# Score tiles and row scores share one ring of five PSUM banks, and all projections move to even slots behind a values product

## The diff under test

The banks are handed out beforehand by a walk over the slots in PE's order: each score half and each row score half takes the next of five banks, and waits for the reader of what had it five takes earlier, ACT or DVE. The first 24 row score halves keep the three banks they had. The preparation of a late image begins three slots later, which puts the key and query projection in slot 0 and the value projection, now whole, in slot 6 of eight. The output projection moves from slot 7 to slot 6, and the sum with the input and its statistics move one slot earlier too. The max rows' product stays in slot 4.

```diff
-PREP_SLOT = {j: 3 + 8 * (j - EARLY) for j in range(EARLY, N)}
+PREP_SLOT = {j: 6 + 8 * (j - EARLY) for j in range(EARLY, N)}
...
-FIRST_HALF_SLOT = {s + 6: j for j, s in PREP_SLOT.items()}
...
-INVERT_AT, DIVIDE_AT, PROJECT_AT, Y_AT, Y_STATISTICS_AT = (11, 12), 13, 15, 16, 17
+INVERT_AT, DIVIDE_AT, PROJECT_AT, Y_AT, Y_STATISTICS_AT = (11, 12), 13, 14, 15, 16
...
+ROW_SCORES, TILE_SCORES = range(2)
+RING = M_RING + 2
+ROWS_BANK = [(2 + m % M_RING, ROW_SCORES, m - M_RING + 1) for m in range(2 * AHEAD)]
+SCORES_BANK = []
+
+def take_banks():
+
+    took = [(ROW_SCORES, 0)] * 2 + [(ROW_SCORES, len(ROWS_BANK) - M_RING + 1 + i) for i in range(M_RING)]
+
+    def take(kind, banks):
+        banks.append((len(took) % RING, *took[-RING]))
+        took.append((kind, len(banks)))
+
+    for s in range(8 * OWN):
+        for half in range(2):
+            for _ in scored_at(s)[:1]:
+                take(TILE_SCORES, SCORES_BANK)
+            if live((s + AHEAD) // 8):
+                take(ROW_SCORES, ROWS_BANK)
+        for _ in scored_at(s)[1:]:
+            take(TILE_SCORES, SCORES_BANK)
+            take(TILE_SCORES, SCORES_BANK)
...
-        def score_bank(m):
-
-            if m < LAST_SCORES:
-                return ps_t[m % 2], m - 1
-
-            return (ps_m + ps_t)[(m - LAST_SCORES) % (M_RING + 2)], m - M_RING - 1 if m >= LAST_SCORES + M_RING else 0
+        def bank_of(taken):
+            return (ps_t + ps_m)[taken[0]]
...
+            def emptied(taken):
+
+                _, kind, count = taken
+                at_least(pe, (s_mr, s_e)[kind], count)
...
-                at_least(pe, s_mr, m - M_RING + 1)
+                emptied(ROWS_BANK[m])
...
-                bank, emptied = score_bank(2 * n + half)
-                at_least(pe, s_e, emptied)
-                if 2 * n + half == LAST_SCORES:
-                    pe.wait_ge(s_mr, 2 * UNITS * OWN)
+                bank = bank_of(SCORES_BANK[2 * n + half])
+                emptied(SCORES_BANK[2 * n + half])
...
-                    for kt in range(j >= EARLY, QT):
+                    for kt in range(QT):
                         last = mm(v_bank(j)[:, C * kt:C * kt + C], g_of(j)[:, 128 * kt:128 * kt + 128],
                                   cst[:, W_V:W_V + 128], start=True, stop=True)
                     last.then_inc(s_vp, 1)
-                if s in FIRST_HALF_SLOT:
-                    j = FIRST_HALF_SLOT[s]
-                    pe.wait_ge(s_lo, JOB_OF[KEY, j] + 1)
-                    mm(v_bank(j)[:, 0:C], g_of(j)[:, 0:128], cst[:, W_V:W_V + 128], start=True, stop=True)
```

More of the change, by code:

```diff
@@ L185 @@
 WARM_LAST = (1, 1, 1, 2)
-LAST_SCORES = 2 * (UNIT0[OWN - 2] + 8 * 2 - AHEAD)
 POOL, VECTOR, NONE = range(3)
@@ L246, in scored_at @@
     return [(p, r)] if r <= last else []
+ROW_SCORES, TILE_SCORES = range(2)
[16 more added lines that the diff above has]
+            take(TILE_SCORES, SCORES_BANK)
+take_banks()
+assert len(ROWS_BANK) == 2 * UNITS * OWN and len(SCORES_BANK) == 2 * UNIT0[OWN]
 def query_at(s, after):
@@ L714, in _ @@
                         nc.scalar.activation(probs[:, n % P_RING, 512 * half:512 * half + 512],
-                                             score_bank(2 * n + half)[0][:, :], ACT.Exp, scale=SCALE).then_inc(s_e, 1)
+                                             bank_of(SCORES_BANK[2 * n + half])[:, :], ACT.Exp, scale=SCALE).then_inc(s_e, 1)
                 if r == MAX_AT and live(i + 1):
@@ L804, in row_maxima @@
                 dve.wait_ge(s_ms, m + 1)
-                vec.tensor_reduce(row_max[:, p % 2, w, half:half + 1], ps_m[m % M_RING][:, 0:n * L],
+                vec.tensor_reduce(row_max[:, p % 2, w, half:half + 1], bank_of(ROWS_BANK[m])[:, 0:n * L],
                                   AX.X, ALU.max).then_inc(s_mr, 1)
@@ L1005, in row_scores @@
                     pe.wait_ge(s_norm, 2)
-                at_least(pe, s_mr, m - M_RING + 1)
+                emptied(ROWS_BANK[m])
                 for k, j in enumerate(KEYS[p][2 * half:2 * half + 2]):
-                    last = mm(ps_m[m % M_RING][:, L * k:L * k + L],
+                    last = mm(bank_of(ROWS_BANK[m])[:, L * k:L * k + L],
                               qstack[0:PARTS, p % Q_RING, h, 128 * qt:128 * qt + 128],
```

## The program it belongs to

```python
q = xt @ wq.T + bq                      # xt: (B, 26 images, 256 positions, 128 channels)
k = kv @ wk.T + bk                      # kv = xt[:, idx]: 3 or 4 neighbours of each image
v = kv @ wv.T + bv
scores = einsum('bthqd,btkhd->bthqk', qh, kh) / sqrt(dh) + key_bias      # 4 heads of 32
out = einsum('bthqk,btkhd->btqhd', softmax(scores), vh) @ w_out.T + b_out
x = x + out
# then x + four sweeps (down, up, right, left): new = cur + relu(conv1d(prev, w))
```

## Baseline

| | before |
|---|---|
| time, median of 3 runs | 392.71 us (392.62 to 392.92) |
| profiled execution: time | 392.68 us |
| profiled execution: span of the slowest core | 390.9 us |
| spans of the eight cores | 389.5 to 390.9 us |
| granted PE clock, by core | 0.990 to 0.996 |
| PE busy | 374.9 us (96%) |
| DVE busy | 311.9 us (80%) |
| POOL busy | 185.3 us (47%) |
| ACT busy | 153.7 us (39%) |

### Profiler output for the unedited kernel

The page is one execution under the profiler, slowest core; times in us unless marked ns, Lnnn a source line. Parts: engine busy times, 40 slices in busy tenths (PEclk is TensorE's granted clock), DMA queues, the critical chain, the costliest instruction groups (busy, mean ns, idle before and its releaser), DMA issues.

```text
span 390.9 us, 13020 instructions; the slowest of 8 cores (389.5 to 390.9 us)
## 1 busy us (share of the span) xinstructions
PE 374.9 (96%) x5480; PEld 308.2 (79%) x5480; DVE 311.9 (80%) x869; ACT 153.7 (39%) x325; POOL 185.3 (47%) x165
## 2 busy tenths in 40 slices
PE   7996999999999999999999998999999989999997
PEld 3565977777777777778676645999999989999996
DVE  3899978889988887987989987777777767777775
ACT  1793376666666675566455766300000000000000
POOL 8400086995999999699595000122211101114442
PEclk9999699999999999999999999999999999999999
DMA  7459738543413303312100004000000000000111
GB/s 175 162 144 228 196 96 255 108 127 101 132 40 104 107 17 96 110 44 69 41 3 2 3 2 158 27 4 2 4 4 3 2 4 3 3 3 8 56 53 69
DMA packets 14341, 27.04 MB, mean 69 GB/s; under 512 B 1690, under 2 KB 10090, under 8 KB 14154
## 3 DMA queue, kind: packets, MB, share of 16 engines
q1 hardware_dynamic: 14246, 26.19, 23.9%
q10 hardware_dynamic: 36, 0.02, 0.0%
HBM read 16.78 MB, written 9.31 MB: 67 GB/s over the span
## 4 chain that ended last, share of the span: by engine, by line
PE 80%; DVE 13%; issue 2%; ACT 2%; DMA 1%; SPq 1%; DVEq 0%
PE ps_t L1232 14%; PE ps_t L1022 12%; PE ps_m L1232 12%; PE ps_o L1232 11%; PE ps_m L1008 11%; PE ps_o L1154 10%; DVE row_max L805 4%; PE ps_o L1049 3%; PE ps_k L1085 2%; DVE sums L520 2%; DMA cst<-small_dram 1%; DVE stats L799 1%; PE ps_o L1170 1%; DVE recip L885 1%; PE ps_k L1186 1%
## 5 line engine op out<-in xcount | busy, mean ns | idle before, releaser
L805 DVE TENSOR_REDUCE row_max<-ps_m 128x1 f32<-128x512 f32 x208 | 122.9, 637 | 19.5 <-PE ps_m L1008 18.6
L714 ACT ACTIVATE probs<-ps_t 128x512 f32<-128x512 f32 x177 | 96.7, 598 | 57.1 <-PE ps_t L1022 55.8
L520 POOL TENSOR_TENSOR sums<-sums,probs 128x1024 f32<-128x1024 f32 x36 | 85.6, 2378 | 5.2
L1008 PE MATMUL ps_m<-kstack,qstack 96*128 96x256 f32 x384 | 81.9, 296 | 0.7 <-DVE row_max L805 0.5
L1022 PE MATMUL ps_t<-qstack,kstack 98*128 98x256 f32 x354 | 81.2, 313 | 0.1
L520 POOL TENSOR_TENSOR sums<-probs 128x1024 f32<-128x1024 f32 x22 | 52.3, 2379 | 52.1 <-ACT probs L714 52.0
L617 POOL COPY state<-before 128x104 f32<-128x104 f32 x44 | 12.1, 274 | 121.6 <-DVE before L972 121.6
L1022 PEld LDWEIGHTS ps_t<-qstack,kstack 98*128 98x128 f32 x354 | 55.4, 190 | 16.9 <-issue 11.6
L1008 PEld LDWEIGHTS ps_m<-kstack,qstack 96*128 96x128 f32 x384 | 61.5, 195 | 4.0 <-DVE row_max L805 3.3
L1154 PE MATMUL ps_o<-probs,v 128*32 128x256 f32 x768 | 51.8, 385 | 0.1
L1232 PE MATMUL ps_o<-before,w_pairs 128*64 128x91 f32 x960 | 47.7, 241 | 0.0
(11 more groups left out here) (141 smaller groups left out, 459.0 us busy)
## 6 DMA issues: line engine op xcount, KB each, us to landing
parts_of_k_and_q<-parts SPq DMA_DIRECT2D x29, 256.0 KB, 3.0
kstack<-parts_of_k_and_q SPq DMA_DIRECT2D x17, 256.0 KB, 3.6
qstack<-parts_of_k_and_q SPq DMA_DIRECT2D x12, 256.0 KB, 3.6
kstack<-parts_of_k_and_q SPq DMA_DIRECT2D x17, 128.0 KB, 3.6
x_all<-x_dram SPq DMA_DIRECT2D x4, 512.0 KB, 8.7
w_later<-sweep_dram SPq DMA_DIRECT2D x1, 1728.0 KB, 8.2
qstack<-parts_of_k_and_q SPq DMA_DIRECT2D x12, 128.0 KB, 3.3
out_dram<-out_cols SPq DMA_DIRECT2D x3, 416.0 KB, 2.4
```

Of the source, the lines that this page charges most:

```text
L520: engine.tensor_tensor(sums[:, place, :], first, probs[:, tile % P_RING, :], ALU.add).then_inc(s_add[adder], 1)
L714: nc.scalar.activation(probs[:, n % P_RING, 512 * half:512 * half + 512], score_bank(2 * n + half)[0][:, :], ACT.Exp, scale=SCALE).then_in ...
L805: vec.tensor_reduce(row_max[:, p % 2, w, half:half + 1], ps_m[m % M_RING][:, 0:n * L], AX.X, ALU.max).then_inc(s_mr, 1)
L1008: last = mm(ps_m[m % M_RING][:, L * k:L * k + L], qstack[0:PARTS, p % Q_RING, h, 128 * qt:128 * qt + 128], kstack[0:PARTS, PLACE[j], h, :] ...
```

## Timing with the edit

Change in run time: +1.5%.

The changed kernel takes 398.6 us (397.98 to 399.56) where the kernel before, run beside it, takes 392.81 us: a ratio of 1.015, 95% interval 1.0136 to 1.0165, or 5.9 us slower. The profiled execution took 398.48 us with a span of 396.7 us on its slowest core; the spans of the cores were 394.7 to 396.7 us at a granted PE clock of 0.991 to 0.995, so every core is longer, at the same clock as before. One run of the kernel before took 432.3 us in a disturbed state of the chip; without it the median is 392.71 us, and the ratio and the difference go by that.

What follows compares the result with a forecast made beforehand. The prediction took PE to set the pace. From 392.71 us it took 0.6 for merged value projections and 0.6 for the shared ring, and added 0.2 for bunching: 391.7 us, range 388.9 to 393.6.

Steps and rivals of the forecast that it cites:

- PE alone sets the pace where the change acts: From 100 to 120 us PE is busy all 20.00 us, DVE 17.90; in 175 us of attention PE waits 1.5 us.
- moving the projections saves PE nothing: Behind a values product: a moved projection pays the 0.20 us itself, 0.86 plus 0.20, and the pair after takes 0.24.
- The rival of 4 us: Projections behind values products and their following pairs escape the 0.20 us at 18 to 20 places: about 389 us, chance one in four.
- merging the half value projections gains 0.6 us: In nine images, one whole value projection replaces two halves, saving an estimated 0.07 us per merged visit, 0.6 us.
- the shared ring takes back 0.6 us: Five banks shared by score tiles and row scores recover 0.6 of the 1.5 us PE waits for row maxima.
- bunching the projections adds 0.2 us: Projections bunched together were taken to cost perhaps 0.2 us, against the gains.
- a way to 395 us: DVE runs dry in slot 6's 2.3 us stretch; PE then waits 0.2 us per image, 12 times; any slower result: 0.17.

## Afterwards

### Why the prediction was wrong

The main cause: the moves put PE's extra work and DVE's extra work into different halves of the image. The long projections now stand in slots 6 and 0 of eight, where DVE runs out of row scores (the dry stretch). DVE's low parts (what rounding left of keys and queries) and both of its reciprocals fall into slots 2 to 5 (the crowd), and PE loses up to 0.67 us per image in slot 6, waiting for a row maximum of slot 5. With the key and query projection of late images back in its old slot, their value projection whole in the slot of its old second half, and all else changed, the kernel took 393.5 us instead of 398.6. With 0.75 us less of DVE's work per image in slot 4 the 0.67 us were gone and it took 394.7, where the same cut gave the kernel before 0.95 us.

The sizes can be worked out from rows of the two traces, for an image with four neighbours (eight key tiles). Products that write 32 rows or fewer are called narrow. A pair of score products takes 0.24 us, a values product 1.00, the pair behind narrow products 0.20 more, row sums 0.43, the max rows' product 0.42, the whole key and query projection 0.86, the output projection 0.43, half a value projection 0.22. DVE takes 0.60 us from one row maximum to the next.

| | slots 2 to 5 | slots 6 to 1 | image |
|---|---|---|---|
| PE before | 3.84 + 2.40 + 0.43 + 0.42 + 0.22 + 0.86 = 8.2 | 3.84 + 2.40 + 0.43 + 0.43 + 0.22 = 7.3 | 15.5, measured 15.44 |
| PE after | 3.84 + 2.40 + 0.43 + 0.42 = 7.1 | 3.84 + 2.00 + 0.43 + 0.63 + 0.45 + 1.06 = 8.4 | 15.5 |
| DVE before | about 7.0 | 4.8 + 0.8 + 0.4 + 0.3 = 6.3 | 13.3 |
| DVE after | 7.8 (111.25 to 119.09 us) | 4.8 + 0.4 + 0.3 = 5.5 | 13.3 |
| the larger of the two, after | 7.8 (DVE) | 8.4 (PE) | 16.2, measured 16.38 |

PE's two columns add up to 15.5 us, before and after. Before, PE was the longer in each half. After, DVE is the longer in slots 2 to 5 and PE in slots 6 to 1. The image takes nearly the sum of the two maxima, so the banks, five at most, don't carry the 2.9 us that DVE stands idle over to the other half. The sums were made up after the measurement, but they hold for other kernels too: they give 15.5 us for the late preparation put back, for the shortened reciprocal and for the shared ring in the old slots, where the same image took 15.52, 15.69 and 15.32, and 16.2 for the new slots with the old rings, where it took 16.53.

Point by point:

- That PE alone sets the pace where the change acts, as it was busy for all of 20 us: right for the kernel before (the chain ran on PE alone from 98 to 120 us), and taken over to the changed one, where it isn't so.
- That moving the projections saves PE nothing, since what 0.20 us is saved on the score products behind a narrow product is paid by the projection itself: right to the digit. The key and query projection takes 1.06 us instead of 0.86, the output projection 0.63 instead of 0.43, and the pair behind them 0.24 or 0.25. The rival of 4 us gained there fell. The Trainium skill, "TensorEngine Tiling (Array Packing)", section Key Properties, says that changing the tiling mode drains the array; the trace agrees in so far as the 0.20 us is met once, at whatever stands first behind the narrow products.
- That merging the half value projections gains 0.6 us, since the pair behind a half takes up to 0.19 us too much: the pair behind the whole one takes 0.24 or 0.25, as forecast, but the shared ring alone, with the halves in place, has 0.24 or 0.25 there too, where the kernel before had 0.24 to 0.44. So the merge has nothing left to gain beside the ring: the prediction counted one gain in two terms.
- That the shared ring takes back 0.6 us: right direction, too small. Alone it made the kernel 1.6 us faster (390.96 against 392.56 us), more than both terms together, and in the new slots it is worth 4.1 us.
- That bunching the projections adds 0.2 us: this is the step that failed. The new slots cost 7.6 us with the shared ring (398.6 against 390.96) and 10.2 us with the old rings. The cause was half seen: the prediction named a way to 395 us, in which DVE runs dry in the long stretch of slot 6 and PE then waits 0.2 us per image, and gave a slower kernel 17% in all. It looked at one stretch on PE, and not at which slots DVE's own follow-up work went to. The low parts follow the key and query projection by two slots, so they went from slot 7, behind the reciprocals, to slot 2, ahead of them.
- The time, 391.7 us with up to 393.6 allowed, was 6.9 us short of the 398.6 measured. Two errors partly cancel in that: the ring gave more than was said, and the moves cost more still.

How the loss divides is settled in part. Putting the late preparation back undid the crowd in slots 2 to 5 and the dry stretch in slots 6 and 0 together. The shortened reciprocal thinned out the crowd alone, with DVE as long idle in the dry stretch as ever, and left only 2.2 us of loss (394.71 us against 392.56 for the kernel before beside it). So most of the 5.9 us needs the crowd; no run fills the dry stretch and keeps the crowd. Open too is how the 2.6 us, by which the kernel with the late preparation put back stays behind the shared ring in the old slots, divide between the whole value projection and the output projection: its chain has pairs of 0.33 us instead of 0.24 in the stretch that each of them left, and what held these pairs isn't shown.

### What to carry to other kernels

When work moves in the program of the engine that sets the pace, lay out every other nearly full engine by the same slots, with the work that follows the moved one. Here the time of an image came within some 0.3 us of the sum, over stretches longer than the buffers can bridge, of the larger engine's time; a share such as "17.9 of 20 us busy" hides which stretch is full. A move that gains nothing on the pacing engine (here 0.20 us saved and 0.20 us paid) has only its risks left. The Trainium skill, "Perfetto Trace Analysis", section Optimization Strategy, says that performance may be improved by interleaving regimes whose most-contended engine differs; the runs agree, as the kernel before had the work of both engines mixed, and parting it cost 10.2 us with its banks and 7.6 with the shared ring.

### What the hardware showed

A delay of PE by another engine is listed only in part as a wait. In the changed kernel the list has 2.8 us of waits on row maxima, at eight places; from start to start the same eight are 4.1 us late, and other score pairs, which take 0.3 us instead of 0.24, are not listed at all. The start of an instruction that comes once per image shows the whole delay. A reciprocal out of PSUM on 128 partitions took 0.95 us for 128 columns and 0.20 us for 8, about 6 ns for each further column, while a maximum over 512 columns took 0.64 us, 1.2 ns for a column: the two reciprocals of 128 columns cost DVE as much as three such maxima.
